# A ring of 72 chunks in place of 48, and the sizes of the loads that fill it

**Profiler page.** One profiled execution on the slowest core, in us unless ns is written; L12 is line 12 of the kernel. 1 busy time (PEld: TensorE's weight loads), 2 busy tenths in 40 slices (PEclk: granted clock), 3 DMA queues, 4 the chain that ended last, 5 costly groups with the idle time before them and its releaser, 6 DMA issues.

```text
span 130.3 us, 7668 instructions
## 1 busy us (share of the span) xinstructions
PE 104.3 (80%) x2793; PEld 98.5 (76%) x2793; DVE 61.3 (47%) x257; ACT 69.5 (53%) x118; POOL 1.3 (1%) x23
## 2 busy tenths in 40 slices
PE   1029909993899998993981999799999959999990
PEld 0029809992899997993971999699999949999990
DVE  0010074555456554551556455455555535565542
ACT  3070033773357775773760367577777736676640
POOL 4000000000000000000000000000000000000000
PEclk9999995999689999999998699999999999999999
DMA  4989899898898998989989899999999999999941
GB/s 110 485 373 532 362 441 464 362 532 373 385 520 362 475 430 373 532 362 464 441 373 532 365 419 475 410 407 393 445 453 431 406 414 437 404 420 412 394 170 40
DMA packets 3634, 52.72 MB, mean 404 GB/s; under 512 B 416, under 2 KB 1056, under 8 KB 1840
## 3 DMA queue, kind: packets, MB, share of 16 engines
q1 hardware_dynamic: 3632, 52.70, 95.5%
HBM read 52.04 MB, written 0.66 MB: 404 GB/s over the span
## 4 chain that ended last, share of the span: by engine, by line
PE 51%; DMA 36%; DVE 6%; issue 3%; ACT 1%; DVEq 1%; ACTq 0%; POOLq 0%
PE main_ps L289 45%; DMA ring<-x_piece 31%; DMA first<-x_first 4%; PE b_ps L281 3%; PE a_ps L281 2%; DVE main_ps L221 1%; DVE inverse L209 1%; DVE divisor L208 1%; DVE weights L229 1%; ACT floats L191 0%; ACT short_floats L185 0%; DVE is_zero L207 0%; DVE held_movie L237 0%; DVE held_company L237 0%; DVE floats L232 0%
## 5 line engine op out<-in xcount | busy, mean ns | idle before, releaser
L289 PE MATMUL main_ps<-weights,floats 128*64 128x65 f32 x2736 | 96.2, 231 | 14.2 <-DVE weights L229 9.2
L289 PEld LDWEIGHTS main_ps<-weights,floats 128*64 128x64 f32 x2736 | 91.0, 143 | 19.4 <-ACT floats L191 7.7
L191 ACT CAST floats<-ring 128x512 f32 x114 | 65.5, 616 | 50.8 <-PE main_ps L289 36.1
L229 DVE COPY weights<-ring 128x64 f32 x171 | 33.4, 196 | 47.5 <-PE main_ps L289 30.6
L232 DVE CAST floats<-ring 128x512 f32 x57 | 24.4, 427 | 0.0
L281 PE MATMUL a_ps<-first_weights,first_floats 128*128 128x195 f32 x8 | 2.9, 548 | 7.5 <-ACT short_floats L185 7.5
L281 PEld LDWEIGHTS a_ps<-first_weights,first_floats 128*128 128x128 f32 x8 | 2.5, 330 | 7.8 <-issue 7.8
L221 DVE COPY main_ps<-b_ps 128x260 f32<-128x260 f32 x2 | 0.9, 438 | 9.1 <-PE b_ps L281 9.1
L183 ACT CAST first_floats<-first 128x2048 f32<-128x2048 int32 x1 | 1.9, 1898 | 4.5 <-DMA first<-x_first 4.5
L240 DVE COPY first_weights<-first 128x512 f32<-128x512 f32 x1 | 0.4, 427 | 6.5 <-DMA first<-x_first 6.5
L281 PEld LDWEIGHTS b_ps<-first_weights,first_floats 128*128 128x128 f32 x24 | 3.4, 224 | 0.0
(11 more groups left out here) (33 smaller groups left out, 8.2 us busy)
## 6 DMA issues: line engine op xcount, KB each, us to landing
ring<-x_piece SPq DMA_DIRECT2D x7, 4608.0 KB, 21.5
ring<-x_piece SPq DMA_DIRECT2D x2, 2880.0 KB, 21.0
ring<-x_piece SPq DMA_DIRECT2D x1, 3456.0 KB, 19.5
ring<-x_piece SPq DMA_DIRECT2D x1, 2304.0 KB, 22.1
ring<-x_piece SPq DMA_DIRECT2D x1, 1728.0 KB, 23.0
first<-x_first SPq DMA_DIRECT2D x1, 1280.0 KB, 5.8
ring<-x_piece SPq DMA_DIRECT2D x1, 1152.0 KB, 23.7
ring<-x_piece SPq DMA_DIRECT2D x2, 576.0 KB, 24.7
```

The lines of the kernel that those rows point to most:

```text
L191: nc.scalar.copy(slot_floats[s][:], ring[:, r % RING_ROUNDS, s * CHUNK + FACTORS:(s + 1) * CHUNK]).then_inc(converted_by_act, 1)
L229: nc.vector.tensor_copy(slot_weights[s][:, 0:FACTORS], chunk[:, 0:FACTORS].bitcast(F32)).then_inc(weights_set, 1)
L289: last = nc.tensor.matmul(main_ps[h:h + FACTORS, j, :], idx[:, j * P + h:j * P + h + FACTORS], w, start=False, stop=False, skip_group_chec ...
```

**Old kernel.**

| what | before |
|---|---|
| time, median of 3 (lowest to highest) | 132.19 us (131.95 to 133.16) |
| the profiled execution: its own time, its span | 132.26 us, 130.3 us |
| mean granted TensorE clock | 0.961 of full speed |
| busy: TensorE matmul, ScalarE, VectorE | 80%, 53%, 47% of the span |
| queue of the loads, share of 16 engines | 95.5% of the span |
| bytes moved, mean rate | 52.72 MB, 404 GB/s |
| chain of waits, by engine | PE 51%, DMA 36%, VectorE 6% |

**Reference program.**

```python
d, m, c, p, q = (a.astype(float32) for a in (decade, movie, category, person, company))
# d: 512x12, m: 512x7500, c: 512x32, p: 512x12500, q: 512x2500; each W has 64 columns
decades    = norm(norm(d @ W_dec, sum(d, axis=1)), sum(m, axis=1))   # norm divides where the sum is not 0
movies     = m @ W_mov
categories = norm(c @ W_cat, sum(c, axis=1))
persons    = norm(p @ W_per, sum(p, axis=1))
companies  = norm(q @ W_com, sum(q, axis=1))
return concatenate([decades, movies, categories, persons, companies], axis=1)
```

**Modification.** The ring holds 72 chunks. The first 144 chunks come in eight loads instead of ten, the last 27 in nine instead of eight. Loads before end at chunks 16, 32, 48, 64, 80, 96, 112, 124, 134, 144, 152, 158, 162, 165, 167, 169, 170, 171; after, at 24, 48, 72, 96, 114, 127, 137, 144, 150, 155, 159, 162, 165, 167, 169, 170, 171. All else is the same.

```diff
-RING_CHUNKS = 48
+RING_CHUNKS = 72
 RING_ROUNDS = RING_CHUNKS // ROUND
...
 PIECES = []
-for _n in (16, 16, 16) * 2 + (16, 12, 10, 10) + (8, 6, 4, 3, 2, 2, 1, 1):
+for _n in (24, 24, 24) + (24, 18, 13, 10, 7) + (6, 5, 4, 3, 3, 2, 2, 1, 1):
     PIECES.append(Piece(PIECES[-1].end if PIECES else 0, _n))
 assert PIECES[-1].end == N_CHUNKS
 assert all(p.first // RING_CHUNKS == (p.end - 1) // RING_CHUNKS for p in PIECES)
```

**After the run.** New time over old: 1.0363, so slower.

| what | before | after |
|---|---|---|
| time, median of 4 runs each (lowest to highest) | 132.43 us (131.95 to 133.16) | 137.22 us (136.43 to 138.25) |
| the profiled execution: its own time, its span | 132.26 us, 130.3 us | 137.25 us, 135.4 us |
| mean granted TensorE clock | 0.961 | 0.924 |
| TensorE matmul busy | 104.3 us, 80% | 106.1 us, 78% |
| queue of the loads, share of 16 engines | 95.5% | 91.7% |

The changed kernel takes 1.0363 times as long, 95% interval 1.0324 to 1.0401: slower by 4.8 us. In the experiments, runs that are over 1.5% above the fastest run of the same kernel are left out: two of the four with the new sizes in a ring of 48 (143.52 and 144.14 us), and two of the ten with the fourth load halved (135.27 and 135.93 us), whose median is 132.61 us without them and 132.67 with them.

A forecast was written before the change was run, and what follows sets the result against it. Loads and TensorE were taken as nearly balanced, with whole-load landings deciding: person starts 6.7 us later, less 2.1 us of saved waits, makes 4.6 us later. Predicted 136.8 us, between 135.2 and 138.4.

The forecast's parts named there:

- the bytes would come no sooner with a larger ring: Queue of loads: share already 0.99 at 425 GB/s, so a larger ring only issues loads earlier.
- a load counts from when it has landed whole: All loads: a load's first chunk waits for its last; bytes come at 0.694 us a chunk.
- The sum: Whole kernel: person starts 6.7 us later, less 2.1 us of saved waits, 4.6 us later in all.
- fourth load lands: Chunks 72 to 95, one load: landing at about 61.20 + 16 x 0.694 = 72.3 us.
- from landing to its first chunk: Chunk 72: TensorE begins it some 0.8 us after the landing, at 73.1 us.
- start of person, against before: After three chunks and the break, person starts at about 78.0 us, 6.7 us later than 71.29.
- waits saved in person: Person: TensorE, behind the loads, never waits, saving earlier waits of 0.82 and 1.31 us, 2.1 us.
- person's matmuls: Person: its matmuls stay the same, as does the clock's dip after the break.
- TensorE would run out by about 69 us: Before chunk 72: TensorE will have used up its landed chunks by about 69 us.
- the late first load would be taken up: First load of 24: lands later, near 22 us, a delay taken up by the later waits for loads.
- the finer last loads would bring nothing: Last loads: finer sizes bring nothing, as TensorE is then busy with what landed long before.
- longer rows could save the time: Rows of 55296 B some 5% faster: fourth load 3.5 us earlier, end about 133.3 us; within 1%, chance 0.08.

**Why the prediction was right.**

**The main cause.** The load of 24 chunks that starts at chunk 72 is usable only when all of it has landed, at 73.15 us, and TensorE has then 3 chunks, the break between movie and person (3.30 us) and all of person (96 chunks and the one that holds the remainder) still ahead: 74.03 to 132.25, 58.2 us of work with no wait in it. The bytes are all there at about 125. Cutting that one load in two halves, with the larger ring and all other loads kept, brings the time from 137.22 to 132.61 us (1.0010 of the kernel before, 0.9982 to 1.0037). Cutting the load ahead of it instead gains nothing (137.81 us).

**That the bytes would come no sooner with a larger ring** held. From 2.00 to 124.50 us the queue moved 426 GB/s at a share of 1.00 before and after, and both kernels moved their last bytes shortly after 125 us. The ring of 72 with the loads of before took 132.24 us (0.9993 of the kernel before). The Trainium skill, "DMA: Bandwidth & Descriptors", Specifications, gives 435 GB/s as the ceiling of the 16 engines' way into SBUF; the trace agrees as far as it goes, with these 426 GB/s over 122.5 us without a pause.

**That a load counts from when it has landed whole** held: the three waits for loads of the changed kernel are each for the first chunk of a load of 24. The same page of the Trainium skill, section "Why a DMA increments its semaphore by 16 and not by 1", says that "only the full 16 means 'all data landed'", and this kernel waits for the full 16; the trace agrees, as ScalarE converts nothing of the fourth load before 73.36 us.

**The sum.** The prediction was a start of person 6.7 us later and 2.1 us of later waits saved, 4.6 in all and 136.8 us; 137.22 was measured, a difference of 4.8. Its terms:

| term | predicted | traces of before and after |
|---|---|---|
| fourth load lands | 72.3 us | 73.15 us |
| from landing to its first chunk | 0.8 us | 0.88 us |
| three chunks | 1.6 us | 1.67 us |
| break | 3.3 us | 3.30 us |
| start of person, against before | +6.7 us | +7.7 us (79.00 and 71.29) |
| waits saved in person | -2.1 us | -2.1 us (0.82 and 1.31) |
| person's matmuls | 0 | -0.5 us (53.25 and 53.75) |
| end of TensorE | +4.6 us | +5.1 us (132.25 and 127.17) |

The landing was the mis-sized term, 0.9 us early: it was worked out as the landing of chunk 79 in the kernel before (61.20 us) and 16 chunks at 0.694 us. The traced execution of the changed kernel had a delay of 1.2 us in it that began with the second load, at a packet of instructions between 38 and 40 us, and that no other trace has. With the third load, the fourth, or both halved, chunk 95 landed at 72.0 to 72.4 us, as forecast. Half a microsecond was given back by shorter matmuls of person (127.17 - 71.29 - 2.13 = 53.75 us before, 132.25 - 79.00 = 53.25 after), which the prediction had as the same.

**That TensorE would run out by about 69 us** missed: it ended chunk 71 at 71.92. The third load, late by the same 1.2 us, held it up by 2.49 us at chunk 48, and the 24 chunks behind that wait took 0.59 us each in place of 0.54, as the granted clock was 0.88. It cost nothing, because the fourth load came later still: with the third load halved TensorE was through chunk 71 at 68.5, and that kernel took 137.81 us.

**That the late first load would be taken up** held: chunk 0 started 4.4 us later (23.76 for 19.32), and TensorE still waited for the third and the fourth load.

**That the finer last loads would bring nothing** agrees with the trace, which has no wait in person at all; no run changed them alone.

**That longer rows could save the time** did not happen. From the start on the third load's first chunk in ScalarE (57.01) to that of the fourth's (73.36) lie 16.35 us for 24 chunks: 0.681 us each. In the kernel before, the next load of 16 landed at 72.1 us, 10.9 behind chunk 79, which is 0.68 us each for shorter rows in the same part of the stream. The 0.694 was the mean up to chunk 143, where the pace was slower. The longer rows brought nothing, where 5% was needed.

**What stays open.** The traces are of one execution of each kernel. That of the fourth load halved took 131.85 us, 5.4 less than that of the changed kernel, where the medians are 4.6 apart. Of these 5.4 the wait of 2.10 us at chunk 72 is the smaller part. The third load, 1.2 us sooner, let TensorE start chunk 48 that much earlier (56.50), the shorter wait left the clock at full speed, which saved 1.4 us more ahead of person, and person took 0.9 less (52.33 us, from 74.28 to 126.61, for 53.25). Whether the other three executions of the changed kernel had the delay of 1.2 us isn't known. It isn't what made the change slow: with the third load halved the trace has no such delay, the fourth load landed at 72.4 us, and that kernel took 137.81 us.

**What to carry to other kernels.**

When a queue of loads never runs empty, a deeper ring moves no byte forward; what a size of load changes is when its first chunk may be used. For each load add its whole landing time and all the work that still has to follow its first chunk, fixed breaks included, and compare the largest sum with the end of the bytes: loads should be falling in size well ahead of the point from which that work is longer than the bytes that are left. If loads are made larger, keep small the one in front of a fixed break, here 12 chunks in place of 24.

**What the runs showed of the hardware.**

The same break of 3.30 us ahead of person cost different amounts of clock. With the fourth load halved the 21 chunks behind it ran at a granted clock of 1.00 in 11.28 us; before, the same number took 12.46 at 0.88. With the third and the fourth load halved, in a traced execution of 133.19 us, the slowest of eleven, the clock was lower for longer, 0.51 in the mean from 72 to 79 us:

```profile
72.00:79.00 7.00, 6.03 (x112) 6.03 (x114) 2.61 (x12) 2.47 (x4) 0.00 (x0) 0.51 0.91 392
```

These 112 matmuls, 7 chunks, took 6.03 us, where 3.8 would do at 0.54 a chunk. So person's 96 chunks, with no wait in them, took from 51.40 us (the new sizes of loads in a ring of 48) to 53.72: a spread of 2.3 us, half of what the change cost. Of the waits for loads, those of 1.04, 2.10, 2.16 and 2.20 us left the clock at 1.00 in the stretch behind them; behind one of 2.49 it was 0.88 in the mean, behind one of 7.51, in the ring of 48, 0.51 in the next 6 us, and behind one of 4.69, with the third load halved, 0.50, which is the level of 1.2 GHz, for three chunks:

```profile
73.20:76.10 2.90, 2.87 (x48) 2.68 (x48) 0.52 (x2) 1.74 (x3) 0.00 (x0) 0.50 0.83 358
```

The Trainium skill, "TensorE: Matmul & The Clock Gate", section "HAM oscillation — how this bites in real kernels", tells of kernels whose waits for DMA put TensorE back to half its clock; the trace agrees for the wait of 4.69 us, whose three chunks took 2.87 us in place of 1.67.

One packet of instructions, 16 KB in 1.1 us on one of the 16 DMA engines, lies in the changed kernel's trace where its second load comes to land 1.2 us later than in four other traces (40.6 us against 39.2 to 39.6). From there one engine stayed behind the fifteen others, by 1.2 us in the closing packets of the third and the fourth load (56.4 against 55.2, and 72.7 against 71.5), and both loads could be used only when that engine was done.
